# A fused retention and feed-forward kernel: the output projection one slot earlier, the 272-token set moved from first to next to last

## What was changed

The output projection's four parts go from behind slots 7 to 10 to behind slots 6 to 9. VectorE computes its statistics ahead of the other block's quantization and no longer after it. The ternary steps end one turn earlier. The load of the second feed-forward weight goes from the end of the last attention turn to the end of the turn after it, behind four loads of quantized tokens. The sets become seven of 510, then 272, then 254; so the first set has four token blocks to transpose, and its steps begin in slot 4 of the last attention turn instead of slot 3.

```diff
-        if NB // 4 <= i:
-            r = spread(64, range(NB // 4, NB), i)
+        if NB // 4 <= i < NB - 1:
+            r = spread(64, range(NB // 4, NB - 1), i)
             st_ += [((c - r[0] + 0.5) / len(r), "tern", c) for c in r]
...
-            if i == NB - 1:
+            if i == NB:
+                for b in range(4, 4 + nlb_w[0]):
+                    load_xq(b)
                 s.wait_ge(t_pj, 12 * NB)
                 s.wait_ge(d_w8, 16 * 64)
                 s.dma_start(out=WBIG[:, 16384:32768],
                             in_=dwq[:, 16384:32768]).then_inc(d_w2f, 16)
-            if i == NB:
-                for b in range(4, 4 + nlb_w[0]):
-                    load_xq(b)
...
-            elif i == NB - 1 and gi < 3:
+            elif i == NB - 1 and gi < nlb_w[0]:
                 xq_transpose(t, gi)
             elif i >= NB - 1:
-                ffn_tensor(t, 12 * (i - NB + 1) + gi - 3)
+                ffn_tensor(t, 12 * (i - NB + 1) + gi - nlb_w[0])
...
             if at:
                 kv(i, 0)
+            if wb:
+                wo(i - 1, 0)
             slot(i, 7)
             if at:
                 kv(i, 1)
             if wb:
-                wo(i - 1, 0)
+                wo(i - 1, 1)
...
             slot(i, 9)
+            if wb:
+                b = i - 1
+                q = 17 * (b % 2)
+                v.wait_ge(t_wo, b + 1)
+                if b >= 2:
+                    v.wait_ge(a_ln2, b - 1)
+                v.bn_stats(SA2[:, q:q + 6], bank(5))
+                v.bn_stats(SA2[:, q + 6:q + 12], bank(6))
+                v.drain()
+                v.bn_aggr(SA2[:, q + 12:q + 14], SA2[:, q:q + 12]).then_inc(v_l2, 1)
+            slot(i, 10)
             if has(i - 2) and i < NB:
                 b = i - 2
                 q = 20 * (b % 2)
...
-    sizes = [T - 510 * nmid - 254] + [510] * nmid + [254]
+    sizes = [510] * nmid + [T - 510 * nmid - 254, 254]
...
-    F_BEG = 33
+    F_BEG = 36 - nlb_w[0]
```

More of the change, by code:

```diff
@@ L622, in tensor_program @@
             if wb:
-                wo(i - 1, 1)
+                wo(i - 1, 2)
             if pj:
@@ L628, in tensor_program @@
             if wb:
-                wo(i - 1, 2)
+                wo(i - 1, 3)
             if ln:
@@ L633, in tensor_program @@
             slot(i, 10)
-            if wb:
-                wo(i - 1, 3)
             if pj:
@@ L700, in slot @@
                     evac(i + 1, gi)
-            elif i == NB - 1 and gi < 3:
+            elif i == NB - 1 and gi < nlb_w[0]:
                 xq_copy(s, gi)
             elif i >= NB - 1:
-                ffn_scalar(s, 12 * (i - NB + 1) + gi - 3)
+                ffn_scalar(s, 12 * (i - NB + 1) + gi - nlb_w[0])
         for i in range(-2, NB + 2):
@@ L873, in slot @@
         def slot(i, gi):
-            if i >= NB - 1 and (i > NB - 1 or gi >= 3):
-                ffn_vector(v, 12 * (i - NB + 1) + gi - 3)
+            if i >= NB - 1 and (i > NB - 1 or gi >= nlb_w[0]):
+                ffn_vector(v, 12 * (i - NB + 1) + gi - nlb_w[0])
             elif i == NB - 1 and gi == 0:
@@ L996, in vector_program @@
                                 op0=ALU.subtract, op1=ALU.mult).then_inc(v_xq, 1)
[L997 to L1007, removed]
             slot(i, 11)
@@ L1167, in xq_transpose @@
         elif b < nlb_w[0]:
-            t.wait_ge(a_tb, tbo[("g%d" % (b - 1), NB - 2)])
+            t.wait_ge(a_tb, tbo[("g0" if b == 1 else "g1", NB - 2)])
         elif b == nlb_w[0]:
```

## The computation

```python
x = x + layernorm(attn(layernorm(x)))     # attn: q, k (16 heads of 64), v, g (16 of 128), rotary embedding,
                                          # chunked retention with a decaying state, RMS norm per head,
                                          # times silu(g), times Wo (2048 x 1024)
x = x + layernorm(ffn(layernorm(x)))
# ffn: h = bit_linear(x, w1)              # tokens rounded to 8 bits, weights to -1, 0, 1 times a scale
#      h = silu(depthwise_conv(h, 3 taps along the tokens))    # 4096 hidden channels
#      y = bit_linear(h, w2)
```

## Where the time went without the edit

| | |
|---|---|
| time, median of 3 runs | 2189.11 us |
| the profiled execution's time | 2188.87 us |
| its span | 2187.3 us |
| TensorE busy in the span | 2033.6 us (93%) |
| VectorE busy | 1662.5 us (76%) |
| ScalarE busy | 1303.9 us (60%) |
| share of TensorE in the chain that ended last | 66% |
| share of VectorE in it | 10% |
| share of DMA in it | 7% |

### Its profile

The page is one execution under the profiler, slowest core; times in us unless marked ns, Lnnn a source line. Parts: engine busy times, 40 slices in busy tenths (PEclk is TensorE's granted clock), DMA queues, the critical chain, the costliest instruction groups (busy, mean ns, idle before and its releaser), DMA issues.

```text
span 2187.3 us, 37899 instructions; the slowest of 8 cores (2173.1 to 2187.3 us)
## 1 busy us (share of the span) xinstructions
PE 2033.6 (93%) x11906; PEld 1041.6 (48%) x11906; DVE 1662.5 (76%) x2409; ACT 1303.9 (60%) x1886; POOL 445.8 (20%) x592
## 2 busy tenths in 40 slices
PE   1899999899999999999996799899999999999997
PEld 0455555444445545555553444345454545454554
DVE  1367777777888898888977786778787877778874
ACT  0467787666666656666555665656556565555540
POOL 1123323232323233333322100000000000000102
PEclk8899999999999999999998899999999999999998
DMA  9955665655654545445453412022212111111223
GB/s 176 178 132 154 169 181 153 178 186 173 199 179 126 154 126 150 129 132 157 122 173 115 143 35 49 13 49 49 49 44 53 44 43 44 39 36 39 49 49 77
DMA packets 88194, 237.61 MB, mean 109 GB/s; under 512 B 9387, under 2 KB 17963, under 8 KB 87615
## 3 DMA queue, kind: packets, MB, share of 16 engines
q1 hardware_dynamic: 70447, 184.86, 26.3%
q0 software_dynamic: 17552, 50.34, 14.3%
HBM read 201.60 MB, written 50.34 MB: 115 GB/s over the span
## 4 chain that ended last, share of the span: by engine, by line
PE 66%; DVE 10%; DMA 7%; issue 6%; DVEq 5%; ACT 3%; POOL 2%; SPq 0%; POOLq 0%; ACTq 0%
PE PS L1227 20%; PE PS L1209 18%; PE PS L468 18%; PE PS L556 4%; DMA XS<-x 3%; DVEq L984 2%; DMA WBIG<-wv 2%; DVE R L833 2%; PE PS L541 2%; PE PS L507 1%; PE PS L513 1%; POOL SM L448 1%; DVE WT L866 1%; DVE SST L944 1%; ACT XS L719 1%
## 5 line engine op out<-in xcount | busy, mean ns | idle before, releaser
L468 PE MATMUL PS<-WBIG,R 128*128 128x512 bf16 x3072 | 731.1, 384 | 31.5 <-DMA WBIG<-wv 27.1
L1227 PE MATMUL PS<-WBIG 128*128 128x512 fp8e4 (+2 forms) x2112 | 495.4, 379 | 5.6 <-DVE WBIG L1341 5.5
L468 PEld LDWEIGHTS PS<-WBIG,R 128*128 128x128 bf16 x3072 | 291.5, 99 | 333.2 <-issue 46.2
L1256 ACT ACTIVATE R<-PS,CWB 128x510 f32<-128x510 f32 (+2 forms) x288 | 209.5, 727 | 213.3 <-PE PS L1209 213.2
L1227 PEld LDWEIGHTS PS<-WBIG 128*128 128x128 bf16 (+2 forms) x2112 | 224.1, 107 | 234.3 <-issue 11.9
L1311 DVE SCALAR_TENSOR_TENSOR R<-PS,CWB,R 128x510 f32<-128x510 f32 (+2 forms) x288 | 197.8, 687 | 180.7 <-ACT R L1256 180.2
L1209 PE MATMUL PS<-R,WBIG 128*128 128x512 bf16 (+2 forms) x1280 | 253.9, 344 | 17.7 <-DVE R L1335 17.6
L1209 PE MATMUL PS<-WST,WBIG 128*128 128x512 bf16 x1024 | 243.5, 382 | 1.7 <-DVE R L1335 1.7
L556 PE MATMUL PS<-WBIG,OGT 128*128 128x512 bf16 x1024 | 242.2, 379 | 0.8 <-ACT OO L678 0.8
L1335 DVE SCALAR_TENSOR_TENSOR R<-PS,CWB,R 128x510 f32<-128x510 f32 (+2 forms) x288 | 198.5, 689 | 17.4
L1268 ACT ACTIVATE WBIG<-R 128x510 bf16<-128x510 f32 (+2 forms) x288 | 165.8, 576 | 51.4 <-DVE R L1335 49.7
(11 more groups left out here) (128 smaller groups left out, 2806.2 us busy)
## 6 DMA issues: line engine op xcount, KB each, us to landing
WST<-w1t SPq DMA_DIRECT2D x64, 512.0 KB, 5.6
WST<-w2t SPq DMA_DIRECT2D x64, 512.0 KB, 5.0
R<-x SPq DMA_DIRECT2D x32, 512.0 KB, 6.2
XS<-x POOLq DMA_DIRECT2D x32, 512.0 KB, 7.0
x1s<-XS SPq DMA_DIRECT2D x32, 512.0 KB, 3.6
OO<-x1s POOLq DMA_DIRECT2D x24, 512.0 KB, 5.5
y<-OO SPq DMA_DIRECT2D x24, 512.0 KB, 2.6
R<-cq SPq DMA_DIRECT2D x32, 256.0 KB, 2.7
```

Source lines behind the costliest of these rows:

```text
L468: mm = t.matmul(bank(n % 3), XT[:, (b % 2) * D + c * 128: (b % 2) * D + (c + 1) * 128], W[:, c * wm + off:c * wm + off + 512], start=(c == ...
L1227: mm = t.matmul(obank(o)[0:m, hf * 512:(hf + 1) * 512], ych(w, c, 128 * j, 128 * j + m), W2F[:, c * 1024 + hf * 512: c * 1024 + (hf + 1) * ...
L1256: s.activation(A0[:, (st % 3) * 512:(st % 3) * 512 + n], hbank(st)[:, 1:n + 1], AF.Identity, scale=CW[:, k * 3 + 1:k * 3 + 2], bias=CB[:, ...
```

## Expected

The prediction saw TensorE losing time to scaled-copy waits in attention and a 40 us idle hand-over. Its terms, -9 - 26 + 5 + 7 = -23 us, gave 2166 us, range 2144 to 2190.

## On the chip

New time over old: 0.994, so faster.

The changed kernel takes 2175.42 us (median) beside 2189.32 us for the kernel before: ratio 0.994, 95% interval [0.9925, 0.9955], so 13.9 us faster. The profiled execution took 2174.9 us; the span of its slowest core, core 6, is 2173.3 us.

A forecast was written before the change was run, and what follows sets the result against it.

The forecast's parts named there:

- The attention term: Attention turns: projection a slot earlier, statistics ahead of the quantization, so TensorE's wait for the scaled copy shrinks; 9 us off.
- I let the gap grow by 5 us: Hand-over: longer VectorE and ScalarE instructions, some 17 us on VectorE, largely offset by load and ternary savings; 5 us added.
- The weight load: Hand-over: moved behind the store of x1s, which it stretches to 12.53 us; counted against longer instructions, no separate size.
- warned of no gain: Hand-over: longer steps cost their full VectorE time, load collides with last block's chain; +17 +9, about 2190 us.
- The end term: End of kernel: a 272-token set has three blocks, so eight steps have no matmul; some 7 us lie open.

## Looking back

### Why the prediction was right or wrong

The forecast was 2166 us, a gain of 23 us: 9 from the attention order, 26 from TensorE work moved into the idle hand-over (the stretch from the last projection matmul of the attention stage to the first matmul of W2), less 5 for a longer hand-over and 7 for a hole at the end. The kernel took 2175.42 us, 13.9 us less than before. Direction and range held, but the range, 2144 to 2190, also had room for no gain at all. One term was far off, and two misses behind it cancelled by luck.

**The main cause of the outcome is the order in the attention turns.** With the output projection one slot earlier and its statistics ahead of the quantization, and nothing else changed, the kernel took 2179.19 us, ratio 0.9936 [0.9917, 0.9956]; the whole change has 0.994. With everything but that order the kernel took 2189.87 us, the time of before (2187.70 to 2193.51 us in eleven executions of twelve). The order of the sets, the later weight load and the earlier ternary steps together bring nothing: without the new order they make the hand-over 14.8 us longer and what follows it 18.5 us shorter, and the attention stage, 4.2 us longer there, takes up the rest.

**The attention term was right.** The step was: TensorE waits for the scaled copy out of the projection's banks, because VectorE computes the statistics behind the quantization and GpSimd follows. The chain of the kernel before shows it in a turn (core 7; start, length, what):

```profile
1092.82 0.60 DVE SM L1005
...
1094.24 0.97 POOL SM L448
...
1095.37 0.93 POOL SM L451
1096.44 1.21 ACT XS L719
1097.65 0.14 issue
1097.79 0.22 PE PS L507
```

After, the chain at the same point of a turn holds TensorE alone (core 6):

```profile
1114.64 0.22 PE PS L484 x2
1114.86 0.45 PE PS L540 x8
1115.31 1.73 PE PS L467 x8
1117.04 0.14 PE PS L506
```

Forecast 9 us; the order alone gave 9.6 us in the attention stage, and 13.0 us were measured with the whole change. The same stage took 1114.2 to 1118.3 us in the five profiled executions that share its order and its ternary steps, so differences of some 4 us are scatter; their mean, 1116.7 us, is 10.5 us below the one profile of before. The gain is not even. From scaled copy to scaled copy, mean of eight cores, us:

| turns | before | after | order alone |
|---|---|---|---|
| 1 to 6 | 202.3 | 205.0 | 205.1 |
| 7 to 14 | 291.4 | 284.6 | 285.7 |
| 15 to 28 | 476.0 | 470.3 | 469.3 |

The first turns are 2.7 us slower, the later ones faster. In turns 15 to 28 the kernel before swung between 32.2 and 35.7 us a turn; with the new order a turn takes 33.3 to 34.2 us, and TensorE's idle time between 640 and 1110 us falls from 9.1 us (core 7) to 3.1 us (core 6). The named wait is enough to explain that: it was 7.4 of the 9.1 us. The other waits of these turns, which the forecast left as they were, stayed the same in sum, 15.6 and 15.4 us as means of eight cores between 150 and 1125 us, for the two copies that empty the bank of the transposes. So this step held in its mechanism too. Whether the earlier projection or the earlier statistics does it was not tried apart.

**The step that failed: "I let the gap grow by 5 us."** The hand-over grew by 17.7 us, from 122.7 to 140.4 us, 12.7 us more than allowed. The attention stage gave 4.0 us more than forecast, so the sum lacks 9.1 us in all. The work did move: the rest of the feed-forward is 18.6 us shorter. But the hand-over was not empty time. TensorE did 22.7 us more in it, and its idle time fell by 5.0 us only, from 38.3 to 33.2 us (means of eight cores). VectorE and ScalarE walk through the last attention blocks and the steps of the first set in one program order, TensorE can run at most three steps ahead of them, and the 510-wide steps keep them busy 15.5 and 22.3 us longer there (the first net of the ternary steps that left). The wait for VectorE's filter did shrink, from 17.0 to 7.8 us, but other waits opened beside it, 6.1 us for loads of tokens among them. With VectorE and ScalarE cut to 272 columns of that set, and TensorE left at 512, the hand-over fell to 131.0 us: 9.4 of the 17.7 us are these widths. The forecast had the price, 17 us on VectorE, and set most of it off against a weight load, whose place moved nothing, and against the ternary steps, which were not tried apart.

**The weight load does not matter where the forecast said.** It expected a help from moving the 4 MB load of the second feed-forward weight behind the store of x1s (a block's rows after the first residual sum, written to memory). With the load put back the kernel took 2175.91 us and the hand-over 139.8 us, no difference. The store did fall from 12.53 us (core 7) to 2.6 us, but with the load at either place, and with the attention order alone as well (2.6 to 2.8 us). And the later load stretches another transfer, the residual sum of the last block, from 6.9 us (core 7 before) to 18.8 us (core 6 after). The landing times of the two sums late in the hand-over, before and after:

```profile
DMA to landing us min/median/max: 6.9/7.0/7.0
```

```profile
DMA to landing us min/median/max: 5.4/12.1/18.8
```

In the changed kernel this stretched sum stands in the chain on two cores only, and their hand-over, 139.3 and 140.2 us, is no longer than the mean; with the first set narrow on VectorE and ScalarE it stands there on all eight, with 17.2 to 18.9 us. The forecast had warned of no gain if the longer steps stretch the gap by their full VectorE time, 17 us, and the load collides with the last block's chain. The growth of 17.7 us looks like the first half, but by luck: the widths make 9.4 us of it. The collision does take place, but in the changed kernel it costs nothing that the runs show.

**A new wait, and why it was not the cause either.** TensorE waits 5.3 to 7.1 us on every core for tokens of the second set, whose loads stand in SyncE's program behind a store that the last blocks release late. With these loads a turn earlier the wait is gone and the hand-over still takes 139.1 us: 3.4 us of it came back as a wait for VectorE's filter. The 8.3 us that the narrow set leaves above the hand-over of before are not settled. TensorE itself is busy 20.9 us longer there than before, the loads cost 5.6 us, and the residual sum of 18.11 us stands in that chain; narrow set and earlier loads were not run together.

**The end term was right in kind and too small.** A short set has three output blocks, so eight steps have no slice beside them while the last set is quantized. From the last W1 matmul to the last slice there were 44.4 us for 25 slices (25 x 1.73 = 43.2), and there are 42.7 us for 17 (29.4): 12 us more uncovered, not 7. The difference came back elsewhere: with the short set first, the kernel before had a hole of the same kind early in the feed-forward, 6.1 us long, which the forecast did not count. So the rest came out at 18.6 us beside the 26 - 7 = 19 us of the forecast because two misses cancel. The window table (start:end, length, busy TensorE, weight loads, VectorE, ScalarE, GpSimd, clock, DMA share, GB/s), core 7 before and core 6 after:

```profile
1360.00:1380.00 20.00, 16.70 (x77) 6.65 (x76) 11.95 (x19) 12.45 (x17) 2.34 (x5) 1.00 0.04 7
1380.00:1400.00 20.00, 17.18 (x75) 7.52 (x76) 16.38 (x27) 13.07 (x19) 0.00 (x0) 0.91 0.05 14
```

```profile
1360.00:1380.00 20.00, 20.00 (x95) 9.99 (x93) 15.66 (x24) 9.92 (x14) 1.52 (x4) 1.00 0.07 21
1380.00:1400.00 20.00, 20.00 (x101) 10.91 (x100) 16.91 (x27) 13.00 (x18) 0.91 (x1) 1.00 0.24 55
```

The hole came with the short set at all three places tried: with the set one place before the last 510 the end was covered again (44.4 us for 25 slices), and the rest of the kernel gained 1.2 us in all, because TensorE then idled 7.6 us between 2020 and 2060 us, in part at a granted clock of 0.74.

### What to carry to other kernels

An idle gap of one engine is room only if the engines that cause the gap have room too: price the filler on those first, by their program order, and do not set that price off against savings that no trace shows on the path (here it was about half of a growth of 17.7 us). A unit of work that is smaller than the others can leave a hole of its own wherever it stands, as the short set did at three places, so moving it may only move the hole. A statistic that another engine's long chain waits for belongs ahead of work that is needed later, even when the wait that shows is a microsecond a turn; here this was tried together with an earlier projection, and the two gave some 10 us in the attention stage.

### What the runs showed of the hardware

The hole that the short set leaves at the end of the changed kernel costs more than its length. In the window table after, core 6 (start:end, length, busy TensorE, weight loads, VectorE, ScalarE, GpSimd, clock, DMA share, GB/s):

```profile
2115.30:2129.00 13.70, 5.17 (x19) 1.70 (x17) 7.83 (x17) 3.70 (x6) 2.13 (x5) 0.66 0.07 10
2129.00:2159.00 30.00, 29.63 (x128) 15.23 (x126) 13.77 (x18) 1.20 (x1) 4.15 (x5) 0.93 0.11 19
```

With TensorE busy 5.17 of 13.7 us the granted clock was 0.66, a mix of its two levels, 1.2 and 2.4 GHz, and 0.93 in the slices that follow, which took 30.11 us in place of 16 x 1.73 = 27.7. The Trainium skill (TensorE: Matmul & The Clock Gate, part 1 on the clock gate) says that the slow clock is the default and that activity releases it; the trace agrees. When the token loads were issued a turn earlier, a wait removed on one queue came back in part as a wait on another engine (5.3 to 7.1 us of loads against 3.4 us of VectorE). And one 4 MB load stretched whichever 512 KB transfer ran beside it: the store of x1s from 2.6 to 12.53 us, or the residual sum from 6.9 to 18.8 us, though SyncE issues the load and GpSimd the sum. The Trainium skill (DMA: Bandwidth & Descriptors, "Issuing engines are not separate DMA queues") says that transfers issued by any engine run on the same 16 DMA engines and interleave there; the trace agrees with these two numbers.
